# Two layers of cross attention: a loop over rounds and one plan against straight code and another plan

**Trace summary.** One profiled execution on the slowest core, in us unless ns is written; L12 is line 12 of the kernel. 1 busy time (PEld: TensorE's weight loads), 2 busy tenths in 40 slices (PEclk: granted clock), 3 DMA queues, 4 the chain that ended last, 5 costly groups with the idle time before them and its releaser, 6 DMA issues.

```text
span 1252.6 us, 31084 instructions
## 1 busy us (share of the span) xinstructions
PE 1069.8 (85%) x10512; PEld 732.3 (58%) x10512; DVE 997.4 (80%) x2254; ACT 731.9 (58%) x1383; POOL 542.2 (43%) x845
## 2 busy tenths in 40 slices
PE   3985388989989998999889998999989999999855
PEld 2554266666656666666656665666656666666543
DVE  5845578888878887888878888888878988888747
ACT  2444366766656666667656665667656666666533
POOL 5131232545435454545434454545444444535423
PEclk8977799999989999999989999999999999999979
DMA  7342333342424343333324342433323343332121
GB/s 258 93 129 79 97 89 90 80 109 75 111 69 118 89 114 86 101 98 91 106 56 113 85 123 77 114 97 87 106 61 110 85 114 87 90 89 76 33 73 51
DMA packets 120147, 119.26 MB, mean 95 GB/s; under 512 B 66757, under 2 KB 71571, under 8 KB 120007
## 3 DMA queue, kind: packets, MB, share of 16 engines
q1 hardware_dynamic: 120007, 117.35, 34.3%
HBM read 34.01 MB, written 18.67 MB: 42 GB/s over the span
## 4 chain that ended last, share of the span: by engine, by line
PE 58%; DVE 22%; issue 8%; ACT 5%; SPq 4%; DMA 2%; POOL 1%; DVEq 1%; ACTq 0%; POOLq 0%
PE misc L626 27%; PE misc L729 12%; PE turned L762 6%; PE heads_out L781 5%; DVE prob L1112 4%; DVE top L1104 4%; PE scores L711 3%; SPq L403 3%; PE scores L750 3%; DVE probT L1119 3%; DVE xT L1086 2%; ACT q_full L896 1%; DVE cf L1080 1%; ACT probT L915 1%; DVE zT L1086 1%
## 5 line engine op out<-in xcount | busy, mean ns | idle before, releaser
L1119 DVE TENSOR_TENSOR probT<-turned,probT 128x384 f16<-128x384 f32 (+1 forms) x512 | 236.9, 463 | 125.3 <-ACT probT L915 125.2
L915 ACT ACTIVATE probT<-turned 128x384 f16<-128x384 f32 (+1 forms) x512 | 196.6, 441 | 120.0 <-PE turned L762 119.4
L1104 DVE TENSOR_REDUCE top<-scores 128x8 f32<-128x616 f32 x256 | 199.8, 780 | 48.3 <-PE scores L750 35.1
L910 ACT ACTIVATE prob<-prob 128x616 f32<-128x616 f32 x256 | 185.8, 726 | 69.4 <-DVE prob L1112 68.7
L762 PE MATMUL turned<-ident,prob 128*128 128x128 f32 x1280 | 189.4, 280 | 37.8 <-DVE probT L1119 22.6
L1112 DVE TENSOR_TENSOR prob<-scores,top 128x616 f32<-128x616 f32 x256 | 203.4, 795 | 12.3
L729 PE MATMUL misc<-w_o,cT 128*128 128x512 f16 x768 | 184.4, 381 | 27.2 <-DVE xT L1086 14.0
L762 PEld LDWEIGHTS turned<-ident,prob 128*128 128x128 f32 x1280 | 153.9, 144 | 87.9 <-DVE probT L1119 21.1
L549 POOL TENSOR_TENSOR q_st<-q_full,q_st 128x512 f16<-128x512 f32 x128 | 149.5, 1168 | 112.2 <-ACT q_full L896 112.2
L781 PE MATMUL heads_out<-v_now,probT 128*128 128x66 f16 (+1 forms) x3840 | 185.8, 201 | 4.1 <-DVE cf L1136 3.0
L626 PE MATMUL misc<-zT,w_q 128*128 128x512 f16 x744 | 177.8, 383 | 13.1 <-DVE xT L1086 10.8
(11 more groups left out here) (117 smaller groups left out, 1383.4 us busy)
## 6 DMA issues: line engine op xcount, KB each, us to landing
q_stack<-q_st SPq DMA_DIRECT2D x768, 64.0 KB, 2.0
xb<-x SPq DMA_DIRECT2D x64, 256.0 KB, 2.9
result<-cf SPq DMA_DIRECT2D x64, 256.0 KB, 2.4
v_now<-v_all SPq DMA_DIRECT2D x32, 396.0 KB, 3.7
k_now<-k_stack SPq DMA_DIRECT2D x32, 231.0 KB, 2.8
x<-w_turned SPq DMA_DIRECT2D x3, 1024.0 KB, 6.4
k_stack<-q_stack SPq DMA_DIRECT2D x24, 77.0 KB, 3.8
x<-wk SPq DMA_DIRECT2D x1, 1024.0 KB, 8.7
```

Of the source, the lines that this page charges most:

```text
L910: act.activation(p, p, ACT.Exp, scale=SCALE / UPW).then_inc(s_exp, 1)
L915: act.activation(probT[HI][u % 2][:, a:z], turned[:, part, 0:z - a], ACT.Copy).then_inc(s_phigh, 1)
L1104: dve.tensor_reduce(mx, s, AX.X, ALU.max).then_inc(s_top, 1)
L1119: dve.tensor_tensor(probT[LO][u % 2][:, a:z], turned[:, part, 0:z - a], probT[HI][u % 2][:, a:z], ALU.subtract).then_inc(s_plow, 1)
```

**Old kernel.**

- time, median of 3 (lowest, highest): 1256.43 us (1253.25, 1258.02)
- the profiled execution: its time, its span: 1254.63 us, 1252.6 us
- mean granted TensorE clock: 0.956
- busy: TensorE, VectorE, ScalarE, GpSimd: 1069.8, 997.4, 731.9, 542.2 us
- chain of waits: TensorE, VectorE, issue, ScalarE: 58%, 22%, 8%, 5%

**Task.**

```python
# x (4, 2048, 512), ctx (4, 77, 512), 16 heads of 32, float32
def layer_0(x, xf):
    xn, fn = layernorm(x) * gx + bx, layernorm(xf) * gf + bf
    q, k, v = xn @ Wq, fn @ Wk, fn @ Wv
    return x + softmax(q @ k.T / sqrt(32)) @ v          # by head
def layer_1(query, key_value):
    Q, K, V = query @ Wq.T + bq, key_value @ Wk.T + bk, key_value @ Wv.T + bv
    context = softmax(Q @ K.T / sqrt(32)) @ V           # by head
    return layernorm(context @ W_o.T + b_o + query) * g + b
out = layer_1(layer_0(x, ctx), ctx)
```

**Patch.** The loops and the classes that stood for their counters are gone; all 19 rounds are written out on every engine. The order within a step is now spelled by strings: T turns probabilities, V weighs values, S makes scores, an item is kind, tile and bank (m is `misc`, a and b the two banks of a half of `scores`, t is `turned`), and `<` and `>` are the halves of a projection. In a steady round four steps hold turnings alone (3, 2, 2 and 3 of them), twelve hold one projection, two of these with a turning in its middle; in five of the twelve the scores come behind the projection. VectorE takes the low halves of five turnings (SOON) at the end of the same step, the others in the step after. The waits of TensorE for a bank are worked out from who used it last. The orders of loads and stores, of statistics and of GpSimd's work are moved to fit. Shown is the core; the plans of the first and last rounds are left out.

```diff
-    plan = {0: (None, "qb0"), 1: ("cT3", "qb1"), 2: (None, "qb2"), 3: (None, "qb3"), 4: ("zT0", "wo2"),
-            5: ("zT1", "zT2"), 6: ("zT3", "wo3"), 7: ("xT0", "xT1"), 8: (None, "qa0"), 9: ("xT2", "qa1"),
-            10: (None, "qa2"), 11: ("cT0", "qa3"), 12: (None, "xT3"), 13: ("cT1", "wo0"), 14: (None, "wo1"),
-            15: ("cT2", None)}
...
+    steady = ["T V qb1m S",
+              "T V S qb2m",
+              "T V qb3m S",
+              "T V S cT3m zT2a zT3b",
+              "T V wo2m S",
+              "T V S wo3m",
+              "T V S qa0m",
+              "T V S xT0m xT1a",
+              "T V qa1m S",
+              "T V qa2m S",
+              "T V S xT2m xT3a",
+              "T V qa3m< S cT0a qa3m>",
+              "T V S qb0m",
+              "T V S wo0m< cT1a wo0m>",
+              "T V S wo1m",
+              "T V S cT2m zT0a zT1b"]
...
+    def made_in(m, s):
+
+        ended = [i for i in items(m, s) if i not in ("T", "V", "S") and i[4] != "<"]
+        at_end = items(m, s)[-1:] == ended[-1:] and (len(ended) == 1 or ended[-1][0] in ("qa", "qb", "wo"))
+        return (ended[:-1], ended[-1:]) if at_end else (ended, [])
...
+    def act_row(m, s):
+
+        mid, _ = made_in(m, s)
+        if (m, s) in act_rows:
+            return act_rows[m, s]
+        ready = [i for i in mid if not any(j[4] == "<" for j in items(m, s)[:items(m, s).index(i)] if len(j) > 1)]
+        return made_in(*step_before(m, s))[1] + ["P", "E"] + ready + ["X"] + [i for i in mid if i not in ready]
+
+    def dve_row(m, s):
+
+
+        mid, end = made_in(*step_before(m, s))
+        mid = [i for i in mid if i[:2] not in SOON]
+        soon = [i for i in made_in(m, s)[0] if i[:2] in SOON]
+        return ["M"] + end + ["B"] + mid + ["0", "I", "1", "X", "N", "Y"] + soon
+
+
+    SOON = [("cT", 1), ("cT", 3), ("xT", 0), ("xT", 2), ("cT", 2)]
...
+    def banks_before():
+
+        held, before = {}, {}
+        for m in ROUNDS:
+            for s in range(STEPS):
+                for i in items(m, s):
+                    if i == "V" or i in ("T", "S") and not unit_at(m, s + 2 * (i == "S")):
+                        continue
+                    if i == "T":
+                        user, banks = ("T",) + unit_at(m, s), ["t0", "t"]
+                    elif i == "S":
+                        user, banks = ("S",) + unit_at(m, s + 2), [f"a{s % 2}", f"b{s % 2}"]
+                    elif i[4] == ">":
+                        continue
+                    else:
+                        user, banks = i[:3], [i[3] + str((s + 1) % 2) if i[3] in "ab" else i[3]]
+                    before[user] = [held[k] for k in banks if k in held]
+                    for k in banks:
+                        held[k] = user
+        return before
...
-            def do_misc(m, s, place, midway=lambda: None):
-                item = item_at(m, s, place)
-                if item is None or item[0] in turned_from:
-                    midway()
-                if item is None:
-                    return
-                kind, t, b = item
+            def bank_free(user):
+
+                for before in BEFORE[user]:
+                    if before[0] == "S":
+                        pe.wait_ge(s_sub, unit(*before[1:]))
+                    elif before[0] == "T":
+                        pe.wait_ge(s_plow, 2 * unit(*before[1:]))
+                    elif before[0] in QUERIES:
+                        pe.wait_ge(s_qfull, FULL[before])
+                    else:
+                        pe.wait_ge(s_low, LOW[before])
+
+            def do_item(kind, t, b, letter, part):
                 bank = bank_of(kind, t, b)
-                if place == 1:
...
-                if not is_int(n, 2):
-                    pe.wait_ge(s_sub, n - 2)
-                if in_bank:
-                    pe.wait_ge(s_low, LOW.done(*in_bank))
+                bank_free(("S", layer, b, u))
...
                     now, last, after_next = (unit_at(m, s + i) for i in (0, -1, 2))
-                    if now:
-                        turn_prob(*now)
-                    if last:
-                        weigh_values(*last)
-                    if after_next:
-                        make_scores(*after_next, a_item_before(m, s))
-                    do_misc(m, s, 1, midway=lambda: do_misc(m, s, 0))
-
-            for m in range(FIRST, 2):
-                round_(m)
-            with pe.Fori(1, STEADY // 2) as k:
-                round_(At(k, 0))
-                round_(At(k, 1))
-            for m in range(STEADY, BLOCKS + 2):
+                    for i in items(m, s):
+                        if i == "T":
+                            if now:
+                                turn_prob(*now)
+                        elif i == "V":
+                            if last:
+                                weigh_values(*last)
+                        elif i == "S":
+                            if after_next:
+                                make_scores(*after_next)
+                        else:
+                            do_item(*i)
+
+            for m in range(FIRST, BLOCKS + 2):
                 round_(m)
...
                     now, last, ahead = (unit_at(m, s + i) for i in (0, -1, 1))
-                    if ahead:
-                        find_top(*ahead)
-                    take_low(item_at(*step_before(m, s), 0))
-                    if ahead:
-                        subtract_top(*ahead)
-                    take_low(item_at(*step_before(m, s), 1))
-                    if now:
-                        prob_low(*now, 0)
-                    if last:
-                        invert(*last)
-                    if now:
-                        prob_low(*now, 1)
                     stats = stats_at(m, s)
-                    if stats:
-                        first_part, second_part, b, t = stats
-                        first_part(b, t)
-                    if last:
-                        norm_heads(*last)
-                    if stats:
-                        second_part(b, t)
-                    if isinstance(m, int) and m == -1 and s == 8:
+                    for i in dve_row(m, s):
+                        if i == "M":
+                            if ahead:
+                                find_top(*ahead)
+                        elif i == "B":
+                            if ahead:
+                                subtract_top(*ahead)
+                        elif i in ("0", "1"):
+                            if now:
+                                prob_low(*now, int(i))
+                        elif i == "I":
+                            if last:
+                                invert(*last)
+                        elif i == "N":
+                            if last:
+                                norm_heads(*last)
+                        elif i in ("X", "Y"):
+                            if stats:
+                                stats["XY".index(i)](*stats[2:])
+                        else:
+                            take_low(*i[:3])
```

More of the change, by code:

```diff
@@ L14 @@
 HI, LO = 0, 1
[L17 to L33, removed]
 def parity(b):
-    return (b if isinstance(b, int) else b.c) % 2
+    return b % 2
 def of_parity(b, n):
[L42 to L57, removed]
+    return (b // 2 + 1) * n
 def build(nc, x, ctx_in, ctxT_in, wq0, wk0, wv0, gx, bx, gf, bf, w1T, bq1, bk1, bv1, woT, bo, lng, lnb, out):
@@ L104, in build @@
[L104 to L113, removed]
+    ramp = ["zT0m@0 zT1t@0",
+              "zT2m@0 zT3t@0",
+              "qa0m@0",
+              "qa1t@0",
+              "qa2m@0",
+              "qa3t@0",
+              "T V S",
+              "T V S",
+              "T V S",
+              "T V S",
+              "T V S",
+              "T V S",
+              "T V S",
+              "T V S",
+              "T V S",
+              "T V S"]
@@ new lines, in build @@
+    first = ["T V S zT0m@1 zT1a@1",
+              "T V S zT2m zT3a",
+              "T V S qa0m",
+              "T V S qa1m",
+              "T V S qa2m",
+              "T V S qa3m",
+              "T V S",
+              "T V S xT0m xT1a",
+              "T V S xT2m",
+              "T V S xT3m",
+              "T V S",
+              "T V S",
+              "T V S",
+              "T V S",
+              "T V S qb0m",
+              "T V S zT0a zT1b"]
+    late = ["T V S qb1m",
+              "T V S qb2m< cT3a qb2m>",
+              "T V S qb3m",
+              "T V S",
+              "T V S wo2m",
+              "T V S",
+              "T V S",
+              "T V S",
+              "T V S",
+              "T V S wo3m",
+              "T V S",
+              "T V S cT0a",
+              "T V S wo0m",
+              "T V S cT1a",
+              "T V S wo1m",
+              "T V S cT2a"]
@@ new lines, in build, with row @@
+    last = ["T V S wo2m",
+              "T V S cT3a",
+              "T V S wo3t",
+              "T V S",
+              "T V S",
+              "T V S",
+              "T V S",
```

(173 more changed lines are left out.)

213 lines of the change are left out of this document (77 added, 136 removed).

**Predicted.** TensorE was taken to set the span, busy 62.20 of 67.45 us a round. 1256 less 23 (loops) less 36 (idle time) plus 8 (given back) made 1205 us, 8 times in 10 between 1180 and 1238.

**Outcome.** Run time went down by 4.1%.

The kernel after takes 1205.95 us, the median of 4 runs (1202.26 to 1206.58), against 1256.81 us; the ratio is 0.9594, 95% interval 0.9566 to 0.9621. It is 51 us faster.

What follows compares the result with a forecast made beforehand.

Steps and rivals of the forecast that it cites:

- The loops: At the loop's five returns: 3.08 us standstill plus an estimated 1.5 us of slow clock each, 23 us gone.
- The assumption that written-out rounds have no such gap: In rounds written out, TensorE was assumed to have no standstill like the 3.08 us at the end of a pass.
- The plan: In 14 rounds with full work, half of TensorE's idle time goes, 2.6 us each: 36 us won, 8 us taken back.
- its busy time: TensorE's 62.20 us a round were to stay, as turnings and projections stay the same in number.
- The prediction's check that twelve steps of 4.12 us and four short ones are near a round: In a loop round, 12 one-projection steps of 4.12 us and 4 short ones were said to nearly make its cost.
- What is given back: At three-turning steps, short on TensorE but about 3 us on VectorE, and late scores before the next turning: 8 us lost.
- Where the gain of the plan comes from: In steps with turnings: gathering them into four steps, scores behind a projection and earlier low halves were to cut TensorE's waits.
- The rival: VectorE's work wrongly ordered: four turning steps grow 1.2 us each, 67 us lost against 23 won, 1300 us; slower given 0.07.

**Why the prediction was right.**

The gain of 51 us has two causes that were timed apart: the loops' returns are gone, and the new plan's three parts together let TensorE wait less. With the loops written out and the old plan kept, the kernel took 1231.3 us against 1254.79 us: 23.5 us are the loops. From there to 1205.95 us are 25 us, the new plan; by the ratios to the kernel before, 0.9813 and 0.9594, it is 0.0219 of 1256.8, 27.5 us. In the profiled executions rounds 2 to 14 take 898.55 us before, 878.53 with the loops written out and 848.94 after, which is 20.0 us for the loops and 29.6 us for the plan; two rounds of the written-out kernel with a slow stretch, 1.7 us each, make the first that much smaller and the second that much larger.

(A turning is a transpose on TensorE. A bank is a piece of the memory that TensorE writes into and that VectorE and ScalarE must empty before TensorE may write it again. Scores, projections (wo2 and wo3 are two of them) and turnings share a few banks, `misc` and `scores` among them. VectorE takes the low half of each turned tile.)

**The loops, predicted 23 us.** The prediction took five returns at 3.08 us of standstill and an estimated 1.5 us for the slow clock behind each. The written-out kernel gave 23.5 us. Both halves of the term are seen in the rounds before: TensorE's five stops are 14.3 us together (2.7 to 3.1 each), the rounds with a return last 70.1 to 70.5 us against 67.5, the rounds behind one 67.9 to 70.2 us, on average 1.4 us more than an undisturbed one. TensorE isn't alone in it: VectorE had five stops for issue too, 13.2 us together. By the Trainium skill, page "Runtime: NRT & Kernel Launch", section "Instruction fetch mechanics", "Branching breaks sequential prefetch", and a taken branch whose target isn't at hand waits for a DMA to fetch it. The traces agree in so far as TensorE's stops stand only where the loop jumps back, not at its entry or exit and nowhere in straight code, and in each of the five the only DMA packets are two of the kind instruction, one on queue q8 and one on q14. That the engines wait for just these is inferred; no row ties a stop to a packet.

**The assumption that written-out rounds have no such gap** held: 67.32 us a round, as in the rounds that had been written out before (67.33 us), and TensorE has no wait for issue in them.

**The plan, predicted 36 - 8 = 28 us, measured 25 to 27.5.** The total was right, its make-up less so. TensorE's idle time per round fell from 5.25 to 3.85 us, 1.4 us net, where the prediction had 2.6 gross and 2.0 net of what is given back. The rest came from its busy time, 62.20 to 61.50 us, which the prediction held fixed. This goes with the gathering of turnings: in rounds at full clock TensorE is busy 61.4 to 61.5 us in the kernels with gathered turnings, also with gathering alone (61.37), and 62.0 to 62.5 in those on the old plan. 6 projections of a round had a turning in their middle and 2 have now; whether that is what saves it no run shows by itself. The prediction's check that twelve steps of 4.12 us and four short ones are near a round was loose: the four short ones take 10.2 us together, which makes 59.6 us of 67.45. Its sum didn't use it. What is given back was placed rightly: waits before the turning of probabilities went from 22.6 to 34.6 us, 12 us against the 8 allowed, with 0.42 us behind the step with three turnings and 0.43 us behind late scores. It had not seen that wo2 and wo3 in neighbouring steps would wait for the one bank `misc`, 0.81 us in a round, 11.7 us in all.

**Where the gain of the plan comes from** was the step that failed. The prediction spoke of three measures that each help: gather turnings, scores behind the projection, low halves earlier. The runs say that gathering and late scores each cost time by themselves, and that no two of the three gained anything as they were timed. With the turnings gathered alone, the kernel took 1304.07 us, 73 us more than the old plan written out; gathered with early low halves 1309.4; gathered with late scores 1268.18; late scores in the old plan 1273.35; late scores and early low halves in the old plan 1230.24, the same as without (1231.3). Only all three together reach 1205.95. The waits in the traces point to one reason: after a step of turnings VectorE holds two kinds of bank, `misc` and two of `scores`, and empties them one after the other behind its maximum and subtraction. Early low halves free `misc` in time for the next projection (four of the five do; the fifth frees a bank of `scores`); that projection lasts 2.75 us, in which the `scores` banks are emptied; the scores come behind it. Take one of the two away and TensorE stands at that bank: 2.46 us with the scores first, 1.02 us without the early low half, in the first step of a round. Gathering leaves fewer turnings inside projections, two a round for six, but more banks to empty at once, and that is worse if the order isn't prepared for it.

**The rival, 1300 us,** said that VectorE's work in the wrong order would make each of the four turning steps 1.2 us longer. The two variants with gathered turnings and scores first came near its time (1304.07 and 1309.4 us), but that is luck in part, for its mechanism was another. With gathering alone the four turning steps last 12.2 us together, against 12.0 in the kernel after. It is the steps behind them that grew, the first of a round from 4.6 to 6.4 us, and what was in the wrong order there was TensorE's work, its scores ahead of the projection.

The clock is a second part of the price that the prediction counted only for the loops. With gathered turnings, early low halves and the scores first, a projection behind a 2.46 us wait took 4.44 us instead of 2.76, at a granted clock of 0.61 over it, 1.7 us on top of the wait; each of rounds 2 to 14 of that kernel has at least one such stretch. The old plan written out has one in two of these rounds (68.99 us instead of 67.32), the kernel after has none.

What stays open: early low halves alone were not timed in the old plan. The variants on the old plan use one choice of steps for late scores and early low halves. With both parts, two of the four steps with late scores got 0.9 and 1.1 us shorter, and the steps behind the other two 1.4 us longer each. So late scores in those two alone might win about as much as the whole plan (67.32 - 65.35 = 2.0 us a round), with no turning gathered; that wasn't timed. And the orders of GpSimd, of loads and of statistics changed too; they were not undone alone, so the 73 us of gathering alone hold them as well.

**What to carry to other kernels.**

Price a return of a loop by its standstill and by the slow clock behind it, then compare with a round written out; here 4.7 us for each of five returns (23.5 / 5), in a pass of 138 us. When several banks have to change hands at once, plan the writer's order and the reader's order together: put a long piece of work that needs the bank emptied first ahead of the one whose bank comes late. Don't judge the parts of such a plan one by one: here gathering alone cost 73 us and late scores alone 42 us, no two of the three parts gained in the combinations timed, and together they bring 25 us.

**What the runs showed of the hardware that was not expected.**

The clock can fall after shorter pauses than the loop's 3 us, and it doesn't fall each time. In the old plan written out, two waits of 0.81 us within 2.5 us were followed by a half projection of 2.71 us instead of 1.47, at a granted clock of 0.51, in one round, and not in another with the same waits (0.81 and 0.80 us). In the old plan with late scores, waits of 0.81 and 1.09 us were followed by a half projection of 2.65 us, at a granted clock of 0.53, in one round, and weren't followed by a slow one in the other 12 of rounds 2 to 14 (1.47 us in the next round). With gathered turnings, early low halves and the scores first, a projection behind a wait of 2.46 us kept its 2.76 us in 6 of these 13 rounds. So the waits looked at don't decide it by themselves, and what else does these runs don't show. TensorE's clock has two levels, 1.2 and 2.4 GHz; 0.51 and 0.53 of full speed are the lower one for nearly all of those windows. The Trainium skill, page "TensorE: Matmul & The Clock Gate", section "What's actually happening", says the same of the two levels. Where the clock fell once, the round lasted 1.7 us longer (68.99 instead of 67.32 us, 71.44 instead of 69.77), more than any one of the waits of 0.8 to 1.1 us that preceded it.
